# Plain fp32 products of one transposed x in place of split products, in a gated-attention and mixture-of-experts kernel

## The edit

The transposed x is kept once, in fp32, in two buffers, in place of `xta`, `xh` and `xl`; it is stored and reloaded once, by SyncE. The weights of values and gates are plain fp32. The products of values and gates, and the sum of keys and values, are single fp32 matmuls; the high and low parts of x, the values and the keys are no longer made. The rotated heads have two buffers. The queries' products go to bank 5 in place of bank 2, and in `step_both` the orders of TensorE and VectorE change.

```diff
-        xta = sb("xta", [P, KD, BLK], F32, c1)
+        xt = [sb(f"xt{i}", [P, KD, BLK], F32, c1) for i in range(2)]
-        hr = sb("hr", [P, TB, 4, QK], F32, c1)
-        pb = sb("pb", [P, TB, 2 * QK], F32R, c1)
+        hr = [sb(f"hr{i}", [P, TB, 4, QK], F32, c1) for i in range(2)]
+        qqt, kkt = sb("qqt", [QK, BLK], F32, c1), sb("kkt", [QK, BLK], F32, c1)
...
             def load_v(g):
 
+                sp.dma_start(xt[g % 2][:, :, :], xt_d[g, :, :]).then_inc(ld_xt[g % 2], 16)
                 sp.dma_start(vt[g % 2][:, :, :], vt_d[g, :, :]).then_inc(ld_vt[g % 2], 16)
...
             def last_a(b):
-
-                for s in (st_xh, st_xl):
-                    pool.wait_ge(s, (b + 1) * (16 * NB))
-                pool.wait_ge(p_v, (b + 1) * (NB * TB))
-                load_parts(b * NB)
-                load_parts(b * NB + 1)
+                pass
...
-                act.wait_ge(a_v, g * TB + (t + 1))
-                nc.scalar.activation(vh[:, t, :], vt[g % 2][:, t, :], ACT.Copy).then_inc(a_vh, 1)
...
             def step_a(g, m):
-                kb_low(g)
+                q_and_k(g)
                 q_low(g)
-                if m < NB - 1:
-                    x_low(g + 1, 5)
-                q_and_k(g)
-                v_low(g, 0)
-                v_low(g, 1)
                 if m < NB - 3:
                     x_stats(g + 3)
                 if m < NB - 1:
                     rotate(g + 1)
-                v_low(g, 2)
-                v_low(g, 3)
                 scores(g)
...
             def step_both(g, m, on):
                 routing = Own(dve, o_rt, (g - 4) * 10)
-                kb_low(g)
-                q_low(g)
                 if on[2]:
                     add_bias(g - 2)
-                x_low(g + 1, 5)
-                q_and_k(g)
-                if on[2]:
                     stats_2(g - 2)
                 if on[3]:
                     stats_3(g - 3)
                 if on[1]:
                     stats_1(g - 1)
-                v_low(g, 0)
-                v_low(g, 1)
-                x_stats(g + 3)
-                less_max(g - 4, routing, 2, TB * QK)
+                q_and_k(g)
+                q_low(g)
+                less_max(g - 4, routing, 2, 0)
                 groups(g - 4, routing)
-                v_low(g, 2)
-                v_low(g, 3)
                 if on[3]:
                     scales(0, g)
+                x_stats(g + 3)
                 rotate(g + 1)
                 experts(routing)
                 scores(g)
-                x_scale(g + 3)
                 weights(g - 4)
                 if on[2]:
                     add_x(g - 2, on[3])
-                slots(g - 4, 2, TB * QK + TB * E)
+                x_scale(g + 3)
+                slots(g - 4, 2, TB * E)
...
-            def add_kv(g, t):
-                pe.wait_ge(d_vl, g * TB + (t + 1))
-                nc.tensor.matmul(bank[7][:, :], pb[:, t, :], vh[:, t, :], start=False, stop=False, skip_group_check=True)
-                nc.tensor.matmul(bank[7][0:QK, :], pb[:, t, 0:QK], vl[:, t, :], start=False, stop=False,
-                                 skip_group_check=True).then_inc(p_kv, 1)
+            def add_kv(g):
+
+                m = g % NB
+                for t in range(TB):
+                    pe.wait_ge(a_v, g * TB + (t + 1))
+                    nc.tensor.matmul(bank[7][0:QK, :], hr[g % 2][:, t, 3, :], vt[g % 2][:, t, :], start=(m == 0 and t == 0),
+                                     stop=(m == NB - 1 and t == TB - 1), skip_group_check=True).then_inc(p_kv, 1)
...
-            def project_all(g, m, tiles):
-                pe.wait_ge(d_xl, g * KD + KD)
-                for t in tiles:
+            def values(g, m):
+                for t in range(TB):
                     if m > 0 or t >= 2:
                         pe.wait_ge(a_v, g * TB + (t - 1))
-                    project(bank[t % 2][:, :], g, t, vb_r, wvh, wvl).then_inc(p_v, 1)
+                    nc.tensor.matmul(bank[t % 2][:, :], ones_r[:, :], vb_r[:, :], start=True, stop=False)
+                    for k in range(KD):
+                        ins = nc.tensor.matmul(bank[t % 2][:, :], xt[g % 2][:, k, t * P:(t + 1) * P], wv[:, k, :], start=False,
+                                               stop=(k == KD - 1))
+                    ins.then_inc(p_v, 1)
...
             def mix(g, c, has_prev):
 
                 if c == 0:
-                    pe.wait_ge(ld_xh[g % 2], (g // 2) * 32 + 32)
+                    pe.wait_ge(ld_xt[g % 2], (g // 2) * 16 + 16)
                 if has_prev or c >= 2:
 
                     pe.wait_ge(a_gs, g * KH + (c - 1))
                 for k in range(KD):
-                    ins = three(bank[c % 2][:, :], wgh[:, k, c * P:(c + 1) * P], wgl[:, k, c * P:(c + 1) * P],
-                                xh[g % 2][:, k, :], xl[g % 2][:, k, :], k == 0, k == KD - 1)
+                    ins = nc.tensor.matmul(bank[c % 2][:, :], wg[:, k, c * P:(c + 1) * P], xt[g % 2][:, k, :],
+                                           start=(k == 0), stop=(k == KD - 1))
...
             def step_both(g, m, on):
...
                 turn_xf(g - 4, 0)
                 if m > 0:
-                    add_kv(g - 1, 2)
-                    add_kv(g - 1, 3)
+                    add_kv(g - 1)
                 turn_heads(g, m)
-                pe.wait_ge(a_u, g + 1)
-                if m > 0:
-                    pe.wait_ge(d_rec, g - 4)
-                queries(g + 1)
-                pe.wait_ge(a_xft, (g - 4) * KD + KD)
-                project_all(g, m, range(0, TB // 2))
-                pe.wait_ge(a_u, g + 2)
-                logits(g - 4, 2, TB * QK)
-                project_all(g, m, range(TB // 2, TB))
+                pe.wait_ge(d_rec, g - 4)
+                logits(g - 4, 2, 0)
+                queries(g + 1, 5)
+                values(g, m)
                 score_products(g)
-                if m == 0:
-                    pe.wait_ge(d_rec, NB - 4)
-                first_kv(g, m)
-                count(g - 4, 2, TB * QK + TB * E)
+                count(g - 4, 2, TB * E)
```

More of the change, by code:

```diff
@@ L39, in build_program @@
     G64 = 64
-    ZW = 512
     NPOS = pos_emb.shape[0]
@@ L47, in dram @@
         return nc.dram_tensor(name, shape, dt).ap()
-    xh_d, xl_d = dram("xh_d", [NBLK, P, KD * BLK], F32R), dram("xl_d", [NBLK, P, KD * BLK], F32R)
+    xt_d = dram("xt_d", [NBLK, P, KD * BLK], F32)
     vt_d = dram("vt_d", [NBLK, P, TB * H], F32)
@@ L90, in build_program @@
         prod = [sb(f"prod{i}", [P, TB, 4, HALF], F32, c1) for i in range(2)]
-        hr = sb("hr", [P, TB, 4, QK], F32, c1)
-        pb = sb("pb", [P, TB, 2 * QK], F32R, c1)
-        qqt, kkt = xta[0:QK, 0, :], xta[0:QK, 1, :]
-        kv_lo, kv_sum = (w[0:QK, :, :, :].rearrange("p t h d -> p (t h d)") for w in prod)
+        hr = [sb(f"hr{i}", [P, TB, 4, QK], F32, c1) for i in range(2)]
+        qqt, kkt = sb("qqt", [QK, BLK], F32, c1), sb("kkt", [QK, BLK], F32, c1)
         vt = [sb(f"vt{i}", [P, TB, H], F32, c1) for i in range(2)]
@@ L100, in build_program @@
         ones_b = sb("ones_b", [P, P], BF16, c1)
-        zero = sb("zero", [P, ZW], F32, c1)
         kvd, kvl = sb("kvd", [P, H], F32R, c1), sb("kvl", [P, H], F32R, c1)
@@ L104, in build_program @@
         wq = sb("wq", [P, KD, QK], F32, c1)
-        wvh, wvl, wgh, wgl = (sb(n, [P, KD, H], F32R, c1) for n in ("wvh", "wvl", "wgh", "wgl"))
+        wv, wg = sb("wv", [P, KD, H], F32, c1), sb("wg", [P, KD, H], F32, c1)
         wo = sb("wo", [P, KH, D], F32, c1)
@@ L115, in build_program @@
         cos, sin = sb("cos", [P, S // P, HALF], F32, c1), sb("sin", [P, S // P, HALF], F32, c1)
-        xh, xl = ([sb(f"{n}{i}", [P, KD, BLK], F32R, c1) for i in range(2)] for n in ("xh", "xl"))
         hit_all, hit_was = sb("hit_all", [P, E], F32, c1), sb("hit_was", [P, E], BF16, c1)
@@ L124, in build_program @@
         wraw = sb("wraw", [P, 2, KD, H], F32, c0)
-        wscl = sb("wscl", [P, KD, H], F32, c0)
         qraw = sb("qraw", [P, KD, QK], F32, c0)
@@ L136, in build_program @@
         c0.close()
-        cV = ExitStack()
-        vh, vl = sb("vh", [P, TB, H], F32R, cV), sb("vl", [P, TB, H], F32R, cV)
-        cV.close()
         c2 = ExitStack()
         gsb = [sb(f"gsb{i}", [P, BLK], F32, c2) for i in range(2)]
-        spare = sb("spare", [P, TB * H - 2 * BLK], F32, c2)
         og = sb("og", [P, KH, BLK], F32, c2)
@@ L206, in build_program @@
         ph = {n: sem(f"ph_{n}") for n in ("sp", "act", "dve", "pe", "pool")}
[L207 to L213, removed]
+        ld_x = sem("ld_x")
+        st_xt, ld_xt, st_vt, ld_vt = ([sem(f"{n}{i}") for i in range(2)] for n in ("st_xt", "ld_xt", "st_vt", "ld_vt"))
+        a_sd, a_xt, a_u, a_ta, a_v, a_kvd = (sem(n) for n in ("a_sd", "a_xt", "a_u", "a_ta", "a_v", "a_kvd"))
+        d_stat, d_rs, d_prod, d_head, d_tab, d_at, d_kvl = (sem(n) for n in (
+            "d_stat", "d_rs", "d_prod", "d_head", "d_tab", "d_at", "d_kvl"))
```

(139 more changed lines are left out.)

## The computation

```python
x = _ln(x, ln1_w, ln1_b)
qk = _silu(x @ Wqk.T + bqk)
v = _silu(x @ Wv.T + bv)
heads = qk[..., None, :] * gamma + beta
quad_q, lin_q, quad_k, lin_k = (heads[..., i, :] for i in range(4))
quad_q, lin_q, quad_k, lin_k = map(_rope, (quad_q, lin_q, quad_k, lin_k))
...
attn = jax.nn.relu(quad_att) ** 2
quad_out = jnp.einsum('bgij,bgje->bgie', attn, vg)
lin_kv = jnp.einsum('bgnd,bgne->bde', lk, vg) / n
lin_out = jnp.einsum('bgnd,bde->bgne', lq, lin_kv)
...
gate = _silu(x @ Wg.T + bg)
out = gate * (qo + lo)
out = out @ Wo.T + bo
```

## Where the time went without the edit

| | |
|---|---|
| median of 3 runs | 1885.38 us (1884.64 to 1887.88) |
| the profiled execution's own time | 1884.49 us |
| its span in the trace | 1882.7 us |
| PE busy | 1563.2 us, 83% of the span |
| DVE busy | 1080.5 us, 57% |
| ACT busy | 984.5 us, 52% |
| POOL busy | 989.1 us, 53% |
| mean granted TensorE clock | 0.917 |

### Its profile

How to read it: one execution, slowest core, us unless ns; L and a number is a source line. 1 busy time by engine, 2 the same in 40 slices (tenths; PEclk the granted TensorE clock), 3 DMA queues, 4 the chain that set the end, 5 groups by cost and what they waited for, 6 DMA issues and landing times.

```text
span 1882.7 us, 31222 instructions
## 1 busy us (share of the span) xinstructions
PE 1563.2 (83%) x11265; PEld 1461.8 (78%) x11265; DVE 1080.5 (57%) x3152; ACT 984.5 (52%) x1809; POOL 989.1 (53%) x763
## 2 busy tenths in 40 slices
PE   3788799945678699858993999999999999999930
PEld 2666688744567588758893999999999999999930
DVE  4678236857887147755651455555555555555547
ACT  2555246645555156655541455555555555555545
POOL 0533012865567134853335367777777777777630
PEclk7789899977889899978997999999999999999975
DMA  3333534744444435544434567777687766667657
GB/s 115 126 121 146 173 112 160 223 144 153 167 153 166 168 141 183 191 138 134 152 100 157 154 154 159 159 179 158 148 193 169 174 176 149 156 160 164 125 139 248
DMA packets 180984, 295.97 MB, mean 157 GB/s; under 512 B 38971, under 2 KB 124391, under 8 KB 175197
## 3 DMA queue, kind: packets, MB, share of 16 engines
q1 hardware_dynamic: 107664, 194.96, 31.7%
q0 software_dynamic: 67776, 90.72, 21.6%
q10 hardware_dynamic: 5392, 8.29, 1.6%
HBM read 152.85 MB, written 194.91 MB: 185 GB/s over the span
## 4 chain that ended last, share of the span: by engine, by line
PE 65%; DVE 14%; ACT 7%; POOL 4%; issue 4%; DMA 3%; POOLq 2%; SPq 0%; ACTq 0%; DVEq 0%
PE bank L1583 16%; PE bank L1585 16%; PE bank L1584 16%; PE bank L1683 4%; PE bank L1783 3%; POOL xe_d L513 3%; DVE vl L1151 2%; PE bank L1751 2%; ACT yt L1020 2%; PE bank L1612 2%; POOLq L259 1%; DVE st L1089 1%; DMA xa<-in_x 1%; DVE x2r L1547 1%; DVE st_a L1089 1%
## 5 line engine op out<-in xcount | busy, mean ns | idle before, releaser
L661 POOL DMA_INDIRECT y_d<-eo,sx x320 | 502.7, 1571 | 241.9 <-ACT eo L978 129.0
L1583 PE MATMUL bank<-eh,wh 128*128 128x256 f32 x1536 | 455.5, 297 | 0.6 <-DVE el L1226 0.5
L1585 PE MATMUL bank<-eh,wl 128*128 128x256 f32 x1536 | 439.6, 286 | 0.0
L1584 PE MATMUL bank<-el,wh 128*128 128x256 f32 x1536 | 439.4, 286 | 0.0
L513 POOL DMA_INDIRECT xe_d<-row,dsti x256 | 266.1, 1039 | 180.3 <-issue 87.7
L1583 PEld LDWEIGHTS bank<-eh,wh 128*128 128x128 f32 x1536 | 300.0, 195 | 1.2 <-DVE el L1226 1.2
L1584 PEld LDWEIGHTS bank<-el,wh 128*128 128x128 f32 x1536 | 300.0, 195 | 0.0
L1585 PEld LDWEIGHTS bank<-eh,wl 128*128 128x128 f32 x1536 | 299.1, 195 | 0.0
L1231 DVE TENSOR_TENSOR hf<-bank,sa 128x512 f32<-128x512 f32 x192 | 132.3, 689 | 190.5 <-ACT sa L783 190.5
L783 ACT ACTIVATE sa<-bank 128x512 f32<-128x512 f32 x192 | 114.6, 597 | 230.8 <-PE bank L1585 230.7
L1583 PE MATMUL bank<-wh,hh 128*128 128x256 f32 x768 | 217.6, 283 | 3.1 <-DVE hl L1236 3.1
(11 more groups left out here) (227 smaller groups left out, 3185.9 us busy)
## 6 DMA issues: line engine op xcount, KB each, us to landing
xg<-xe_d SPq DMA_DIRECT2D x160, 289.0 KB, 3.2
wld<-in_w SPq DMA_DIRECT2D x96, 256.0 KB, 4.8
vt_d<-vt SPq DMA_DIRECT2D x16, 1024.0 KB, 3.9
vt<-vt_d SPq DMA_DIRECT2D x16, 1024.0 KB, 7.5
xa<-in_x SPq DMA_DIRECT2D x16, 512.0 KB, 4.8
xh_d<-xh SPq DMA_DIRECT2D x16, 512.0 KB, 2.8
xl_d<-xl SPq DMA_DIRECT2D x16, 512.0 KB, 3.4
xh<-xh_d POOLq DMA_DIRECT2D x16, 512.0 KB, 5.8
```

The lines of the kernel that those rows point to most:

```text
L661: pool.indirect_dma_start(y_d, bass.IndirectOffsetOnAxis(ap=sx[buf][:, t, 0:1], axis=0), eo[buf][:, t, :], None, bounds_check=NT - 1, oob_ ...
L1583: nc.tensor.matmul(dst_, ah, bh, start=start, stop=False, **kw)
L1584: nc.tensor.matmul(dst_, ah, bl, start=False, stop=False, **kw)
L1585: return nc.tensor.matmul(dst_, al, bh, start=False, stop=stop, **kw)
```

## Forecast, written ahead of the run

It took mixing steps as bound by TensorE, key/value steps by a loop through engines, with VectorE leading in steps that do both. Its terms, 18 - 11 - 10 - 7 - 1 = -11 us, gave 1874 us, range 1859 to 1890.

## Timing with the edit

Change in run time: -0.85%.

The changed kernel takes 1869.22 us (median, 1868.50 to 1870.31) against 1885.01 us before: a ratio of 0.9915, 95% interval 0.9898 to 0.9932, so 15.8 us less. The profiled execution took 1868.7 us.

What follows compares the result with a forecast made beforehand.

Steps and rivals of the forecast that it cites:

- The crossings: Where all engines wait for GpSimd's queue before mixing: half of x to reload, SyncE issuing; -3 us first batch, -4 second.
- Mixing steps: The 16 mixing steps, bound by TensorE: eight plain gate products a block cost +1.1 us each block; +18 us.
- the 16 mixing steps carry their part in full: Claim that every mixing step, bound by TensorE, pays all of its dearer gate products: +18 us.
- Key/value steps: Twelve steps lose the low-part subtractions and become bound by TensorE near 17.0 us; -11 us with fewer clock falls.
- the gain of an ordinary step: In each of twelve key/value steps, bound by TensorE near 17.0 us after the change: -0.9 us.
- The forecast of startup: At the kernel's start, one subtraction fewer on the chain: -1 us.
- Steps that do both: Four steps doing key/value and mixing work lose VectorE's excess, 2 to 4 us each: -10 us.
- the strongest way to the other side: Logits and longer sum ahead of queries: steps that do both gain nothing, key/value steps half; +9, 1894 us; slower 0.20.

## Review

### Why the prediction was right, and where its terms were off

The main cause of the 15.8 us is the crossing from key/value steps to mixing steps, where all engines meet. Before the change, GpSimd issued the reloads of two blocks of x just ahead of the meeting, 2 MB, and its queue held the meeting for 12.1 us in the first batch and 15.5 us in the second: in the first until the loads had landed, in the second 4.6 us longer. The change halved the bytes and let SyncE issue them one block ahead, and the way from the last product of the sum of keys and values to the first product of the mix fell from 13.9 and 17.6 us to 6.2 and 6.4. All other stretches of the span add up to about nothing, -0.2 us. With the reload alone moved to SyncE, and all arithmetic as before, the kernel took 1868.6 us, the changed kernel's 1869.2; in the trace 11.6 us of that lie at the crossings, and 5.2 us in a part that nothing had touched. With the reload alone put back to GpSimd in the changed kernel it took 1872.6 us, since half the bytes land in 7.5 us where all of them took 13.

Point by point:

- **The crossings**, forecast at -7 us together, from fewer bytes and another issuer. Right in mechanism, mis-sized: with the last key/value step in them they measured -15.6 us. The forecast gave no working for its 3 and 4 us. Its rows show only the first of the two waits, 12.1 us; the second was 15.5 us, and the load that TensorE waits for instead takes 5.8 and 5.9 us on the chain, partly beside the first gate products.
- **Mixing steps**, forecast at +18 us for dearer gates, 1.1 us a block in 16 steps. A plain product took 0.86 us (0.81 to 0.85 forecast), a gate chunk grew from 2.75 to 3.08 us, and the first five steps of each batch paid the full 1.3 us a step or more. The sixth and seventh paid +0.3 us together in the first batch and -1.5 in the second, and the stretches that hold the two eighth steps became 3.2 us shorter. From the first to the eighth step it was +12.2 us over both batches. The step that failed is "the 16 mixing steps carry their part in full": the sixth and seventh took 24 to 26 us before with TensorE busy for 22.2 to 22.4 of them, so there was idle time that longer products could fill. Which wait gave way was not tried. Part of it is no effect of the products: the slowest of these steps, 26.1 us before, took 23.3 in the run in which only the reload had moved.
- **Key/value steps**, forecast at -11 us, bound by TensorE at 17.0 us. Measured 17.2 us with TensorE busy for 17.2, and -7.8 us in all. Of the 6.0 us of the first batch, 4.3 are one step of 21.5 us before, in which the granted clock had fallen (rows below); steps without a fall went from 17.9 to 17.2 us. The term that was mis-sized is the gain of an ordinary step, 0.7 us and not 0.9, with nothing at all where a step before took 16 to 17 us. The forecast of startup, -1 us, measured -1.4.
- **Steps that do both**, forecast at -10 us because VectorE was the busiest there. This failed: 128.4 us before, 128.3 after. VectorE's load was not what held the rotation: before the change, too, in the second and third of these steps, it came behind a wait of VectorE for ScalarE's root, which comes behind the last values. VectorE runs in order, and with the subtractions gone it stood up to 11.6 us at that wait (1.9 before), with the ready rotation, the routing and TensorE's counts behind it. With only the scales that need the root moved behind the rotation the kernel took 1857.95 us, and the four steps 124.5 in its trace. The prediction had named zero gain here as the strongest way to the other side, but for another reason, the queries standing behind the logits; with the queries moved ahead the kernel took 1867.2 us and the steps stayed at 127.9, so that reason was wrong.

So 1874 us forecast and 1869.2 us measured agree partly by luck: a gain of 10 us that did not come and 3 us too many for the key/value steps were covered by 8.6 us more at the crossings, 6 us less cost in the mixing steps, and 3.2 us in stretches for which the forecast had no term.

The fall of the clock, in the kernel before (columns: stretch, length, then PE, PEld, DVE, ACT, POOL busy, granted clock, DMA share, GB/s):

```profile
110.00:114.00 4.00, 2.23 (x15) 1.54 (x13) 3.92 (x13) 2.99 (x5) 0.00 (x0) 1.00 0.64 262
114.00:118.00 4.00, 2.75 (x12) 1.86 (x13) 3.89 (x9) 1.29 (x3) 0.55 (x1) 0.84 0.01 2
118.00:122.00 4.00, 4.00 (x22) 4.00 (x20) 1.70 (x3) 2.08 (x3) 1.72 (x4) 0.50 0.63 237
122.00:126.00 4.00, 4.00 (x13) 3.42 (x13) 1.28 (x2) 0.38 (x1) 2.25 (x1) 0.50 0.58 161
```

TensorE was busy for 2.2 and 2.8 of two times 4 us, and was then granted 0.50, that is 1.2 of 2.4 GHz, for some 10 us (the 4 us behind these rows stand at 0.88, the next at 1.00). In the changed kernel the same steps run without idle time and at 1.00 throughout.

### What to carry to other kernels

Before a point where all engines meet, look for loads that one engine's queue still has in the air: everybody waits for them, also for those of the block after next. Let the engine issue them whose queue is not waited for, and let only the reader wait. When work is taken off an in-order engine, look at what stands behind its next wait: in the steps that do both, VectorE was busy for 25 and 20 of 32.6 us and its lighter load gained nothing until one wait was moved behind work that was ready. A busy share does not show such a limit; the chain through the kernel before did. Carry a cost in full only into steps in which the engine has no idle time.

### What the runs showed of the hardware that was not expected

Moving loads between issuing engines changes what a meeting waits for. GpSimd's four DMA instructions took 0.55 to 0.76 us each in the trace, but its queue (POOLq) held the meeting until the data were there and longer: the data lanes of the kernel before over 195 to 216 us (0.525 us a digit) and 598 to 628 us (0.75 us a digit) are

```profile
DMA  0000000058999997999999999999994100356999
...
DMA  3405042000000049989999999999940000000149
```

The last of GpSimd's loads landed at 212.0 and 620.7 us, and the meetings ended at 212.2 and 625.3: 0.2 and 4.6 us later. With half the bytes, GpSimd issuing in the changed kernel, it was 0.1 and 4.4 us. So the second meeting waits for something beside the reloads. Its cause was not tried, but the traces point at GpSimd's scatters of rows, which run ahead of the second meeting only: with no GpSimd load at all, the `drain` ended 9.2 us behind the last scatter in the changed kernel (592.1 to 601.3) and 9.2 us behind it with the reload moved to SyncE in the kernel before (597.4 to 606.6), while in the first batch, without scatters, it took 2.5 us in both.

With SyncE issuing in the changed kernel, its last load ahead of the first meeting was issued at 196.0 us and the engines went on at 197.7, with that load on its way until 201.8. The Trainium skill, Perfetto Trace Analysis, section "DMA Instruction — SWDGE (GPSIMD)", says that the profiler's end of such an instruction is the end of writing descriptors and not of the transfer; the trace agrees, with 0.6 us for the instruction beside 7.5 us (median) until the high part landed. That the first meetings wait for the transfer is what the landings in these runs show.
